# A selective-scan block: one rounding piece moved behind the step sizes, four scaled inputs and the normalised z moved to the scalar engine

**Profile.** How to read it: one execution, slowest core, us unless ns; L and a number is a source line. 1 busy time by engine, 2 the same in 40 slices (tenths; PEclk the granted TensorE clock), 3 DMA queues, 4 the chain that set the end, 5 groups by cost and what they waited for, 6 DMA issues and landing times.

```text
span 127.1 us, 1730 instructions; the slowest of 8 cores (124.7 to 127.1 us)
## 1 busy us (share of the span) xinstructions
PE 104.7 (82%) x574; PEld 82.6 (65%) x574; DVE 89.7 (71%) x191; ACT 59.9 (47%) x142; POOL 54.0 (42%) x60
## 2 busy tenths in 40 slices
PE   6999926999806999576779958779999799999991
PEld 5777405798705888444568746566999576677780
DVE  0088998969999568998899976769972427753401
ACT  4369907557174939930014616239875112241510
POOL 8619997998289535984466920000000010000000
PEclk9999997556995559999999999999999999999999
DMA  3999999930000000000000999300000000000001
GB/s 110 201 286 296 334 325 314 350 127 3 0 3 0 0 0 3 0 0 0 0 5 0 288 319 363 164 5 0 0 3 5 0 0 0 0 0 0 0 0 41
DMA packets 2904, 11.26 MB, mean 89 GB/s; under 512 B 456, under 2 KB 968, under 8 KB 2512
## 3 DMA queue, kind: packets, MB, share of 16 engines
q1 hardware_dynamic: 2752, 11.03, 27.1%
q10 hardware_dynamic: 144, 0.14, 0.3%
HBM read 11.03 MB, written 0.13 MB: 88 GB/s over the span
## 4 chain that ended last, share of the span: by engine, by line
PE 49%; DVE 30%; ACT 9%; issue 7%; POOL 2%; DVEq 0%; POOLq 0%
PE ps L1239 9%; PE ps L1057 6%; PE ps L1171 6%; PE ps L1226 5%; DVE arena L721 5%; PE ps L998 3%; PE ps L1037 2%; PE ps L992 2%; PE ps L1059 2%; DVE arena L914 2%; PE ps L1074 2%; PE ps L1160 2%; ACT L440 2%; DVE sp L676 2%; ACT diag L530 2%
## 5 line engine op out<-in xcount | busy, mean ns | idle before, releaser
L721 DVE TENSOR_TENSOR_SCAN arena<-arena,ps 128x512 f32<-128x512 f32 x16 | 19.2, 1209 | 4.3 <-PE ps L1057 3.2
L487 ACT ACTIVATE arena<-dt_sb,negA 128x255 f32<-128x255 f32 x32 | 14.4, 499 | 13.8 <-DVE arena L721 9.8
L356 POOL TENSOR_TENSOR pb<-arena,csb 128x256 f32<-128x256 f32 x16 | 15.1, 944 | 9.2 <-DVE arena L721 4.9
L363 POOL TENSOR_TENSOR lr<-lv,mhalf 128x1 f32<-128x1 f32 x3 | 1.9, 626 | 31.6 <-DVE lv L640 31.6
L1057 PEld LDWEIGHTS ps<-diag,duT 128*128 128x128 f32 x64 | 12.5, 277 | 1.0 <-issue 0.2
L1057 PE MATMUL ps<-diag,duT 128*128 128x128 f32 x64 | 12.7, 365 | 0.0
L1239 PE MATMUL ps<-arena,xT 128*128 128x352 f32 x40 | 12.6, 461 | 0.0
L992 PE MATMUL ps<-cst 128*128 128x256 f32 x52 | 12.5, 381 | 0.0
L1074 PE MATMUL ps<-pb,cst 128*128 128x256 f32 x32 | 11.7, 458 | 0.8 <-POOL pb L356 0.8
L992 PEld LDWEIGHTS ps<-cst 128*128 128x128 f32 x52 | 9.6, 190 | 1.3
L1239 PEld LDWEIGHTS ps<-arena,xT 128*128 128x128 f32 x40 | 7.4, 190 | 3.4
(11 more groups left out here) (201 smaller groups left out, 223.8 us busy)
## 6 DMA issues: line engine op xcount, KB each, us to landing
arena<-in_w SPq DMA_DIRECT2D x2, 1760.0 KB, 11.4
w2s<-in_w SPq DMA_DIRECT2D x1, 1792.0 KB, 18.5
arena<-in_w_gu SPq DMA_DIRECT2D x3, 512.0 KB, 9.8
arena<-in_w_dn SPq DMA_DIRECT2D x1, 768.0 KB, 13.3
kv_bias<-in_kvb SPq DMA_DIRECT2D x1, 640.0 KB, 10.6
wq<-in_w_q SPq DMA_DIRECT2D x1, 384.0 KB, 14.4
row<-in_rows SPq DMA_DIRECT2D x1, 340.0 KB, 9.3
st_in<-in_start SPq DMA_DIRECT2D x1, 289.5 KB, 3.1
```

The lines of the kernel that those rows point to most:

```text
L356: g.tensor_tensor(pb[:, n % 3], hb[:, n % 3, :, L - OWN:], c, ALU.mult).then_inc(sem["p"], 1)
L487: a.activation(dA[:, n % 3, e, 1:L], dt_sb[:, e, 1:L], ACT.Exp, scale=negA[:, e, n:n + 1]).then_inc(sem["dA"], 1)
L721: v.tensor_tensor_scan(flat(hb[:, n % 3]), flat(dA[:, n % 3]), ps[:, DBU[n % 3], :], 0.0, ALU.mult, ALU.add).then_inc(sem["h"], 1)
```

**Starting point.**

| stretch of the span, us | TensorE | VectorE | ScalarE | GpSimd | granted TensorE clock |
|---|---|---|---|---|---|
| 0 to 20 (step sizes at its end) | 15.21 | 12.45 | 11.00 | 14.77 | 1.00 |
| 20 to 28 (first states) | 7.75 | 6.26 | 5.62 | 7.53 | 0.54 |
| 28 to 34 | 6.00 | 6.00 | 2.82 | 4.09 | 0.76 |
| 34 to 54 (states 5 to 13) | 13.89 | 16.95 | 14.23 | 13.81 | 0.74 |
| 54 to 60 (last states, gate of z) | 4.16 | 5.49 | 1.20 | 3.90 | 1.00 |
| 60 to 127 (blocks 2 to 4) | 57.69 | 42.59 | 25.03 | 9.88 | 1.00 |

**Reference program.**

```python
# block 1: selective scan (16 states), 256 inner channels, 256 steps
dt = softplus(dt_proj(x_dbl) + dt_proj_b)            # the step sizes
def step(state, inp):                                # d, b, c, u of one time step
    dA = jnp.exp(d[..., None] * A)
    state = state * dA + (d * u)[..., None] * b[:, None, :]
    y = jnp.einsum('bdn,bn->bd', state, c)
    return (state, y)
y = (y + D * x) * silu(z)                            # z = layernorm(x of the block)
# block 2: weights are rounded to fp8 before they are used
wq = w.astype(jnp.float8_e4m3fn).astype(x.dtype)
```

**Patch.** Piece 1 of the rounding no longer stands ahead of the softplus: its absolute value is sorted behind the start of the scans, its lower bound goes from GpSimd to VectorE, and its two GpSimd sums are sorted among the first states. The scaled inputs of states 7, 11, 13 and 15 go from VectorE to ScalarE, two activations of 128x256 each with a per-partition scale. The normalised z goes from VectorE to ScalarE too, as `z * r + (-mean * r)`; VectorE works out the new bias in one instruction on 128x2. The places of the later GpSimd pieces move by one or two states.

```diff
 SCALED_G = (5, 9)
-SCALED_V = tuple(n for n in SCALED if n not in SCALED_G)
+SCALED_A = (7, 11, 13, 15)
+SCALED_V = tuple(n for n in SCALED if n not in SCALED_G + SCALED_A)
...
-G_EARLY = 0, 1
+G_EARLY = 0,
...
 # GpSimd, rounded()
-                place = {0: 0.5, 1: 2, 4: at(2), 5: at(6), 6: at(11)}
+                place = {0: 0.5, 1: at(1.2), 4: at(4), 5: at(8), 6: at(12)}
...
 # ScalarE, rounded(): absolute values
-                place = [T["conv"] + 1, T["u"] + 1, at(0.6), at(1.6), at(2.6), at(4.6), at(6.6), at(11.2), at(12.2)]
+                place = [T["conv"] + 1, at(-0.2), at(0.6), at(1.6), at(2.6), at(4.6), at(6.6), at(11.2), at(12.2)]
...
+            def inputs():
+                for n in SCALED_A:
+                    yield T["scan"] + T["d"] * (n - 2.5)
+                    scale_ready(a, n)
+                    for t in range(T2):
+                        a.activation(scaled_du(n)[:, t, :], duT[:, t, :], ACT.Copy, scale=bt[:, t, n:n + 1]).then_inc(sem["scaled_a"], 1)
+
             def gate_of_z():
+                yield T["scan"] + T["d"] * 3.2
+                a.wait_ge(sem["zstat"], 5)
+                for e in range(2):
+                    a.activation(zh[:, e, :], xzs[:, e, L - OWN:], ACT.Identity, bias=zmv[:, e, 0:1], scale=zr[:, e:e + 1]).then_inc(sem["zhat"], 1)
...
 # VectorE, gate_of_z()
-                yield T["scan"] + T["d"] * 3.2
+                yield T["scan"] + T["d"] * 0.2
                 v.wait_ge(sem["zrstd"], 1)
-                for e in range(2):
-                    v.tensor_scalar(zh[:, e, :], xzs[:, e, L - OWN:], zmv[:, e, 0:1], zr[:, e:e + 1], ALU.subtract, ALU.mult).then_inc(sem["zhat"], 1)
+                v.scalar_tensor_tensor(zmv[:, :, 0], zmv[:, :, 0], -1.0, zr[:, :], ALU.mult, ALU.mult).then_inc(sem["zstat"], 1)
...
 # VectorE, magnitudes(): lower bounds
-                place = {4: at(1.5), 5: at(5), 6: at(10)}
+                place = {1: at(0.5), 4: at(3), 5: at(6), 6: at(11)}
```

More of the change, by code:

```diff
@@ L88 @@
 SEMS = """xi cv0 conv ctanh u wc dt_pre bt_ps c_ps bt c_hi c_lo cb cb_sb
- zstat zvar zrstd zhat ztanh zg sp_abs sp_t sp_ln sp_small sp_0 sp_1 dt du duT_ps duT diag scaled_v scaled_g dbu dA h p ud yacc yz yT x1
+ zstat zvar zrstd zhat ztanh zg sp_abs sp_t sp_ln sp_small sp_0 sp_1 dt du duT_ps duT diag scaled_v scaled_g scaled_a dbu dA h p ud yacc yz yT x1
  const act_const pool_const zeros setup small scaled
@@ L270, in down_piece, with scale_ready @@
             return GU_PIECES + m // (MF // DN_PIECES)
-        def scale_du(e, n):
+        def scale_ready(e, n):
             i = SCALED.index(n)
@@ L278, in scale_du @@
                 e.wait_ge(sem["dbu"], SCALED[i - 4] + 1)
+        def scale_du(e, n):
+            scale_ready(e, n)
             return e.tensor_tensor(scaled_du(n)[:, :, :], duT[:, :, :], bt[:, :, n:n + 1].to_broadcast([P, T2, D]), ALU.mult)
@@ L625, in keys @@
                     a.activation(kT[:, :, t * P:t * P + P], ps[:, KTB[t]:KTB[t] + 2, :].rearrange("p a b -> p (a b)").rearrange("p (j c) -> p j c", j=HP), ACT.Copy).then_inc(sem["kT"], 1)
-            together(main(), rounded(), gate_of_z(), constants(), keys())
+            together(main(), inputs(), rounded(), gate_of_z(), constants(), keys())
         @block.vector
@@ L882, in gate_of_z @@
                 v.tensor_scalar(zv[:, :], zmv[:, :, 1], LN_EPS, None, ALU.add).then_inc(sem["zvar"], 1)
-                yield T["scan"] + T["d"] * 3.2
+                yield T["scan"] + T["d"] * 0.2
                 v.wait_ge(sem["zrstd"], 1)
-                for e in range(2):
-                    v.tensor_scalar(zh[:, e, :], xzs[:, e, L - OWN:], zmv[:, e, 0:1], zr[:, e:e + 1], ALU.subtract, ALU.mult).then_inc(sem["zhat"], 1)
+                v.scalar_tensor_tensor(zmv[:, :, 0], zmv[:, :, 0], -1.0, zr[:, :], ALU.mult, ALU.mult).then_inc(sem["zstat"], 1)
                 yield T["scan"] + T["d"] * 15.25
                 v.wait_ge(sem["ztanh"], 1)
+                v.wait_ge(sem["zhat"], 2)
                 v.scalar_tensor_tensor(zg[:, :, :], zt[:, :, :], 1.0, zh[:, :, :], ALU.add, ALU.mult).then_inc(sem["zg"], 1)
@@ L1047, in main @@
                         else:
-                            pe.wait_ge(*((sem["scaled_v"], SCALED_V.index(n) + 1) if n in SCALED_V else (sem["scaled_g"], SCALED_G.index(n) + 1)))
+                            if n in SCALED_V:
+                                pe.wait_ge(sem["scaled_v"], SCALED_V.index(n) + 1)
+                            elif n in SCALED_G:
+                                pe.wait_ge(sem["scaled_g"], SCALED_G.index(n) + 1)
+                            else:
+                                pe.wait_ge(sem["scaled_a"], T2 * (SCALED_A.index(n) + 1))
                         if n >= 3:
```

**After the run.** New time over old: 0.969, so faster.

The changed kernel takes 124.88 us (124.60 to 126.15, four runs) against 129.19 us (four runs of the kernel before beside it): a ratio of 0.969, 95% interval 0.964 to 0.974, so about 3.1% faster. Times are medians of all runs of a kernel, and the ratios leave out the few runs in which one half of the chip ran slower at a lower clock. The profiled execution took 124.81 us, and the span of its slowest core is 122.9 us against 127.1.

What follows compares the result with a forecast made beforehand. The prediction took the dependent step-size chain, then VectorE's work in the scan stage with GpSimd's products gating the scans, as the bounds: 129.14 - 2.5 - 2.2 = 124.4 us, range 122.2 to 126.7 us.

Steps and rivals of the forecast that it cites:

- The step sizes: Between 11.24 and 20.20 us: softplus starts about 0.53 us sooner, unstretched VectorE instructions return 0.7, 1.0 and 0.3; 2.5 us in all.
- The scan stage: From 22.75 to 59.58 us: VectorE, busy about nine tenths, loses some 3.3 us net; 2.2 counted, as GpSimd's products gate the scans.
- has room: In the scan stage: ScalarE takes on some 4 us of work and was said to have room for it.
- State 7: In the scan stage: TensorE's 4.67 us wait for this state's input goes once ScalarE makes it early; no separate gain given.
- The later blocks: Behind the scan stage: the rest of the program only shifts, with no gain or loss counted.
- The way to no gain: Scan stage: scans wait for GpSimd, clock drops, four diagonal states take 2.0 us, not 1.05; about 129.5 us; chance within 1% 0.06.

**Why the prediction was right in its sum and wrong in three of its steps.**

**The main cause.** The kernel got 4.3 us faster (129.19 to 124.88) for two reasons. GpSimd no longer works beside the step sizes, which brought 2.5 us. And in the scan stage, from the first scan to the product with the gate of z, TensorE no longer waits for the scaled input of state 7 and then runs at the lower clock, and VectorE has less to do, which together brought the scan of state 12 5.3 us nearer to the first scan on the mean core; 3.1 of these were given back at the end of the stage, where the last scans wait for ScalarE, so that 2.2 us were left (2.8 on the slowest core). Another 1.1 to 1.2 us were given back behind the scan. Forecast was 124.4 us, with 2.5 and 2.2 us for the two stages and nothing given back. That the sum came out so near is in part luck: the gain up to state 12 was put too low, and neither loss was foreseen.

**The step sizes (right, its split was off).** The forecast said that the chain of step-size instructions would end 2.5 us sooner, 0.53 us by an absolute value less on ScalarE and 2.0 us by VectorE instructions no longer stretched beside GpSimd. The first scan came 2.5 us sooner on the mean core (12.67 to 10.15 us from the table load ahead of the softplus), and with the rounding piece moved alone it did as well (10.17). With the absolute value alone put back ahead of the softplus it came only 0.1 us later: what ScalarE saves there VectorE's first instruction of the softplus series mostly loses again, as it waits for GpSimd's earlier piece. So 2.4 of the 2.5 us came with GpSimd's work on this piece taken away. The stretching is a wait: in the kernel before GpSimd's sum ran from 15.07 to 16.34 us, and the product `du`, begun at 15.47, ended at 16.62, 0.28 us behind it; the next series instruction ended at 18.02, again 0.28 us behind GpSimd's 17.74. This agrees with the Trainium skill, "SBUF — State Buffer", section "SBUF: two separate sides", by which VectorE with two SBUF inputs and GpSimd take turns on one pair of ports for a whole instruction. It does not hold for every row: beside GpSimd's lower bound (13.33 to 14.99 us) two VectorE instructions with two SBUF inputs ended before it did, at 14.39 and 14.97 us.

**The scan stage (near in size, wrong in what limits it).** The forecast took 3.3 us off VectorE and counted 2.2, since GpSimd's products would hold the scans back; ScalarE, it said, "has room". The mean stage fell from 36.12 to 33.88 us, 2.24 us; VectorE's busy time in it fell by 2.4 us on the slowest core (32.04 to 29.66), less than forecast. But GpSimd held back nothing that the waits of the scans show: 2.6 of their 3.1 us of idle time waited for ScalarE, which was busy 9.94 of the 10 us from 40 to 50. The step that failed is the room on ScalarE, for which the forecast named no row: over 34 to 54 us of the kernel before ScalarE was busy 14.23 of 20 us, but its last `dA` stand behind a table load of 1.28 us and the tanh of z, and each scaled input in front of them (0.89 us) makes them later. From the scan of state 12 to the product with the gate of z the changed kernel takes 10.39 us in place of 7.33. With the scaled input of state 15 alone given back to VectorE the scan of state 14 began 28.2 us after the first one on five cores, in place of 29.0, and the kernel took 123.39 us, 1.5 us less than the changed one: on the mean core 0.9 us less in the stage and 0.7 us less behind it, where fewer cores met the lower clock.

**State 7 (right that the wait goes, its worth left out).** The scaled input of state 7 was moved from VectorE to ScalarE. The forecast said that TensorE's wait of 4.67 us before the transposes of it would go, and gave it no price of its own; the wait became 0.68. With state 7 alone given back to VectorE the wait came back (2.25 to 5.84 us), the granted clock from 36 to 42 us was 0.50 on all eight cores against 1.00, and by the scan of state 12 the kernel was 3.7 us behind (on core 5, 27.15 us from the first scan against 23.49): 0.66 us for the instruction and 3.05 us in which the scans waited, for TensorE at the lower clock and once for a product of GpSimd. Of this the stage ended only 1.2 us longer on the mean core, and the kernel took 125.88 us, because at the end of the stage the changed kernel loses 2.8 us more than this one, by its wait for ScalarE and the lower clock behind that. So state 7 is the largest single term of the stage that a run shows, and the end of the stage hides most of it.

**The later blocks (wrong).** The forecast had them only shift. The rest of the program took 68.58 us in place of 67.50 on the mean core, with no line of it edited: TensorE's granted clock averaged 0.64 from 70 to 74 us, between its levels of 1.2 and 2.4 GHz, after an idle 1.54 us, and the query product took 1.91 in place of 1.13 us. Each half of the change alone lost the same 1.2 us, though with the piece moved alone it was lost behind the query on every core. With three idle matmuls in that idle time the stretch from the rounded input of block 2 to the query took 12.3 us on all eight cores, in place of 13.2 to 13.5 on seven, but two cores met a drop later, and the time was 125.69 us. The kernel before has the same idle time (1.55 us) without the drop. What else it takes, and why starting sooner by either half brings it on, stays open.

**The way to no gain that did not come.** The forecast's strongest rival had GpSimd's products hold the scans and the clock fall for four more diagonal states, with 129.5 us. By its own numbers (2.0 us in place of 1.05, four times, on top of 124.4) that is 128.2 us. Neither happened: in the changed kernel the scans waited for ScalarE (2.6 us) and TensorE (0.4 us), and the clock was 1.00 from 34 to 50 us; it fell only behind the wait for ScalarE (0.58 from 50 to 54 us).

**What to carry to other kernels.**

When a chain of small VectorE instructions bounds a stage, look at what GpSimd does beside it: work that is not urgent there is worth moving even if it takes the same time later. When work is handed to an engine with a low busy share, look at the instructions behind it in that engine's program, above all ahead of a table load: the last `dA` here cost 2.6 us of VectorE's time while ScalarE's share of the span was 52%. Such a wait at the end of a stage can hide what a change brings in its middle: the late input of state 7 cost 3.7 us by state 12 and only about 1 us by the end. So compare kernels at points inside a stage, too. And two moves need not add up to their separate gains: here 1.1 and 1.4 us alone made 4.3 together, mostly because a loss of 1.2 us that each pays is paid once.

**What the hardware showed that was not expected.**

A VectorE instruction on 128x2 numbers, the new bias of z, took 0.68 us. Its row and GpSimd's beside it, from the timelines of the changed kernel:

```profile
22.48 0.68 DVE L900 SCALAR_TENSOR_TENSOR zmv<-zmv,zr 128x2 f32<-128x2 f32 x1
```

```profile
21.97 1.17 POOL L360 TENSOR_TENSOR pb<-arena,csb 128x256 f32<-128x256 f32 x1
```

It ended at 23.16 us, just behind GpSimd's 23.14: next to a GpSimd instruction the size of a VectorE instruction with two SBUF inputs says little of its time. The two instructions that it replaced took 0.59 us together. A VectorE `tensor_scalar` with one input of 128x2 fared alike: begun at 11.30 us, it took 0.64 us and ended 0.03 us behind GpSimd's sum (11.91).

The loss behind the scan comes in whole steps. Every core of every kernel took, from the rounded input of block 2 to the query, either 12.3 or 13.2 to 13.5 us, and behind the query either 48.2 to 48.4 or 49.4 to 49.6 us; cores that run the same program in the same execution fell on different sides. The Trainium skill, "TensorE: Matmul & The Clock Gate", section "What's actually happening", tells of a like spread at a kernel's start, where the same kernel ran 6, 11 or 14 matmuls at the lower clock in different runs; these traces show such a spread in the middle of a program, and not its reason.
